# A decoder layer on one core: LayerNorms on VectorE, a rearranged first bound chain, slot tables for each engine, and TensorE products that nobody reads

**Profile.** How to read it: one execution, slowest core, us unless ns; L and a number is a source line. 1 busy time by engine, 2 the same in 40 slices (tenths; PEclk the granted TensorE clock), 3 DMA queues, 4 the chain that set the end, 5 groups by cost and what they waited for, 6 DMA issues and landing times. The chain is left out here.

```text
span 473.4 us, 5947 instructions
## 1 busy us (share of the span) xinstructions
PE 342.5 (72%) x1749; PEld 231.8 (49%) x1749; DVE 292.1 (62%) x840; ACT 263.0 (56%) x465; POOL 230.4 (49%) x275
## 2 busy tenths in 40 slices
PE   1417457859898699978899689870537889999460
PEld 0203233436465465645567455670327857768260
DVE  3478989956999799999983543528226302222055
ACT  3564746568877799848737556431324574554021
POOL 4425755534644557444452230724772745455434
PEclk9999965879999899999899997977556999999966
DMA  5999400000000000000000000110111231210343
GB/s 124 277 235 339 144 1 1 0 0 1 0 2 0 2 1 1 1 1 1 1 0 2 1 0 2 44 46 12 39 40 50 77 92 52 75 53 14 91 110 89
DMA packets 29472, 23.94 MB, mean 51 GB/s; under 512 B 5448, under 2 KB 23943, under 8 KB 29440
## 3 DMA queue, kind: packets, MB, share of 16 engines
q1 hardware_dynamic: 27048, 19.50, 14.7%
q0 software_dynamic: 2304, 4.04, 2.6%
q10 hardware_dynamic: 88, 0.03, 0.0%
HBM read 13.73 MB, written 10.52 MB: 51 GB/s over the span
## 5 line engine op out<-in xcount | busy, mean ns | idle before, releaser
L1072 POOL TENSOR_TENSOR yD<-yD,hc 128x512 f32<-128x512 f32 x64 | 84.3, 1317 | 103.5 <-DVE hc L537 97.9
L1398 PE MATMUL bank<-yD,w 128*128 128x512 f32 x128 | 71.9, 645 | 17.1 <-ACT hid L1202 16.6
L502 DVE TENSOR_TENSOR_SCAN h<-a,bank 128x512 f32<-128x512 f32 x64 | 77.8, 1215 | 1.4 <-DVE bank L489 0.4
L1407 PE MATMUL bank<-w,hid 128*128 128x128 f32 x512 | 74.6, 293 | 0.0
L1407 PEld LDWEIGHTS bank<-w,hid 128*128 128x128 f32 x512 | 68.6, 205 | 9.4 <-issue 6.1
L1389 PE MATMUL bank<-rows,selid 99*128 99x512 bf16 x128 | 47.4, 457 | 25.5 <-DVE hc L537 23.5
L1135 POOL DMA_INDIRECT y_rows<-yslot,dest x40 | 39.1, 977 | 30.7 <-DVE yslot L865 21.5
L489 DVE TENSOR_TENSOR bank<-bank,u 128x512 f32<-128x512 f32 x64 | 43.8, 684 | 14.5 <-PE bank L1389 14.2
L1202 ACT ACTIVATE hid<-bank,cols 128x512 f32<-128x512 f32 x64 | 43.4, 683 | 15.5 <-PE bank L1398 9.8
L1060 POOL DMA_INDIRECT slots_in<-xrow,posu x32 | 32.3, 1010 | 32.7 <-DVE locs L684 14.7
L1389 PEld LDWEIGHTS bank<-rows,selid 99*128 99x128 bf16 x128 | 12.8, 106 | 67.4 <-DVE hc L537 47.0
(11 more groups left out here) (235 smaller groups left out, 607.0 us busy)
## 6 DMA issues: line engine op xcount, KB each, us to landing
slots_in<-yslot SPq DMA_DIRECT2D x10, 258.0 KB, 5.7
xe_tok<-slots_in SPq DMA_DIRECT2D x8, 258.0 KB, 3.0
y_rows<-yslot SPq DMA_DIRECT2D x8, 256.0 KB, 5.0
x_tok<-in_x_dram SPq DMA_DIRECT2D x4, 256.0 KB, 3.9
w<-in_L_attn_up_w_dram SPq DMA_DIRECT2D x1, 1024.0 KB
yD<-y_rows SPq DMA_DIRECT2D x4, 256.0 KB, 4.4
xT<-y_rows SPq DMA_DIRECT2D x4, 256.0 KB, 5.9
out_dram<-acc SPq DMA_DIRECT2D x4, 256.0 KB, 2.3
```

The lines of the kernel that those rows point to most:

```text
L502: ins = v.tensor_tensor_scan(state_of(k), decay_of(k).rearrange("p j n -> p (j n)"), drive_of(k), 0.0, ALU.mult, ALU.add)
L1072: pool.tensor_tensor(grp(yD, g), grp(yD, g), read_of(k), ALU.add).then_inc(summed, 1)
L1398: pe.matmul(bank[UP_BANKS[f % 2]][:, 0:width(g)], w1[:, e, f * P:(f + 1) * P], grp(yD, g), start=True, stop=True).then_inc(up_ps, 1)
L1407: ins = pe.matmul(bank[DOWN_BANK][:, j * P:(j + 1) * P], hid[:, m % 2, f, j * P:(j + 1) * P], w2[:, e, f, :], start=(f == 0), stop=(f == F ...
```

**Old kernel.**

| what | before |
|---|---|
| time, median of 3 runs | 478.12 us (476.91 to 478.14) |
| the profiled execution: its time, its span | 475.2 us, 473.4 us |
| busy: PE, DVE, ACT, POOL | 342.5, 292.1, 263.0, 230.4 us |
| first scan of the states starts | 31.11 us |
| granted TensorE clock, mean; 100 to 300 us | 0.887; 0.93 to 0.97 |
| the same, 320 to 340 us; 340 to 360 us | 0.63; 0.50 |
| PE busy from 320 to 360 us (attention of the last group) | 12.6 of 40 us |

**Task.**

```python
# x: (16, 128, 128) f32, ctx: (16, 128, 64) f32; 2048 tokens of 128 values
def recurrence_and_mixture(x):            # of layernorm(x)
    delta = softplus(x @ Wd + bd); Bm = x @ WB + bB; Cm = x @ WC + bC; A = -exp(A_log)   # 16 states
    for t in range(128):
        bar_A = exp(minimum(delta_t * A, 2.0)); bar_B = clip(delta_t * B_t, -2.0, 2.0)
        h = clip(bar_A * h + bar_B * x_t, -100.0, 100.0)
        y_t = sum(h * C_t) + x_t * D_param
    routing = softmax(y @ Wr + br)         # 4 experts, the first one taken
    out = y + top1_w * (silu(y @ up_w[e] + up_b[e]) @ down_w[e] + down_b[e])
    return layernorm(out) * ln_w + ln_b
def attention(q_in, ctx):                  # of layernorm(x), one head, softmax(q k^T) v
    ...
def mixture_of_8(x):                       # of layernorm(x), two experts for each token,
    ...                                    # capacity 640 slots for each expert, first choices first
    return layernorm(x + combined) * ln_gamma + ln_beta
x = x + recurrence_and_mixture(layernorm(x))
x = x + attention(layernorm(x), ctx)
x = x + mixture_of_8(layernorm(x))
```

**Change tried.** Three kinds of edits. First, each engine gets slot numbers of its own for every step (`PRE`, `MIX`, `KV`, `ATT` and further tables), and TensorE sends the row of C for a unit ahead of the work around it, not behind the work of the slot before. Second, chains are built differently: the first group's B and C rows go through a bank of their own, GpSimd splits them, VectorE copies them, adds the softplus and multiplies by |x|; the first group's LayerNorm and three LayerNorms of groups 2 and 3 (`HERE`) are applied by VectorE, from the mean itself; VectorE and not GpSimd prepares the input of every inverse root. Third, TensorE gets 48 products into a free bank, bf16, 99 rows by 512 columns, within the last group's attention; nobody reads them. Most of the tables, the changes of wait targets and the callers that only take another argument are left out here.

```diff
+PRE = [
+    {"DVE": {5: -11, 11: -5, 12: -4, 14: -2, 0: -16},
+     "POOL": {5: -11, 7: -9, 8: -8, 11: -5, 15: 1},
+     "ACT": {1: -15, 2: -14, 3: -13, 4: -12, 6: -10, 7: -9, 11: -5},
+     "PE": {2: -14, 3: -13, 4: -12, 7: -9, 10: -6, 12: -4, 13: -3}},
+    {"DVE": {5: 6, 11: 10, 12: 12, 14: 14, 0: 0},
+     "POOL": {5: 5, 7: 7, 8: 7, 11: 8, 15: 16},
+     "ACT": {1: 2, 2: 2, 3: 2, 4: 4, 6: 8, 7: 7, 11: 10},
+     "PE": {2: 0, 3: 3, 4: 4, 7: 7, 10: 7, 12: 12, 13: 11}},
...
+ATT = [
...
+    {"DVE": {0: 86, 2: 87, 3: 87, 4: 88, 9: 91, 13: 92, 14: 96, 17: 100, 19: 100, 22: 104},
+     "POOL": {0: 84, 3: 87, 5: 90, 13: 94, 14: 96},
+     "ACT": {1: 86, 4: 90, 5: 89, 6: 90, 10: 93, 11: 97, 14: 96, 15: 98, 18: 101},
+     "PE": {5: 90, 6: 90, 7: 93, 11: 93, 12: 94, 15: 98, 16: 101, 20: 101}},
+]
+PLACES = {1: 77, 2: 86, 3: 100}
+FIRSTS = [76, 76, 76, 77, 77, 77, 78, 78, 86, 86, 87, 87, 101, 101, 103, 104]
+SECONDS_SLOT = 87
+SECONDS = [87, 87, 89, 89, 90, 90, 90, 90, 90, 90, 95, 95]
+EARLY_SLOT = 102
+LAST_SLOT = 104
+FC = [7, 8, 9, 10, 11, 12, 13, 14]
+DECAYS = [-4, 0, 2, 6, 12, 15, 20, 25, 28, 32, 36, 40, 44, 48, 52, 56]
+HERE = (2, 3)
+
+
+def pre_at(k, step, engine):
+
+    return next((p for p in range(PG) if PRE[p][engine][step] == k), None)
+
...
 
+        def row_bank(p):
+
+            return PRE_BANK if p else DOWN_BANK
...
+        def wait_normed(engine, k, g):
+
+            if ("normed", k, g) in at:
+                engine.wait_ge(dve_done, at["normed", k, g])
+            else:
+                engine.wait_ge(normed[k], g + 1 if k else g)
+
         @block.vector
...
                 v.wait_ge(dve_done, n[0])
+                root_input(sl, k, g)
+
+            def root_input(sl, k, g):
+
+                do(v.tensor_scalar_add(vpe[:, sl], mv[:, sl, 1], EPS))
+                do(v.tensor_scalar_mul(nmr[:, sl], mv[:, sl, 0], -1.0))
                 at["stats", k, g] = n[0]
 
+            def center_here(k, g, sl, dst, src):
+
+                v.wait_ge(rstd_done[k], g + 1)
+                v.wait_ge(dve_done, n[0])
+                for i in range(sl.start, sl.stop):
+                    do(v.tensor_scalar(dst[:, i, :], src[:, i, :], mv[:, i, 0:1], rstd[:, i:i + 1],
+                                       ALU.subtract, ALU.mult))
+                at["normed", k, g] = n[0]
+
+            def scale_here(g):
+
+                v.wait_ge(ld_affine, 16 * N_AFFINE)
+                for i in tiles_of(g):
+                    do(v.scalar_tensor_tensor(acc[:, i, :], acc[:, i, :], mv[:, i, 0:1], affine[:, 0, :],
+                                              ALU.subtract, ALU.mult))
+                at["scaled", g] = n[0]
+
+            def add_here(g):
+
+                v.wait_ge(rstd_done[1], g + 1)
+                v.wait_ge(biased[1], pre_of(g) + 1)
+                v.wait_ge(dve_done, at["scaled", g])
+                for i in tiles_of(g):
+                    do(v.scalar_tensor_tensor(x_tok[:, i, :], acc[:, i, :], rstd[:, i:i + 1], x_tok[:, i, :],
+                                              ALU.mult, ALU.add))
+                at["normed", 1, g] = n[0]
+                v.wait_ge(dve_done, n[0])
+
             def add_normed(g):
 
+                if g in HERE:
+                    add_here(g)
+                    return
                 v.wait_ge(normed[1], g + 1)
                 v.wait_ge(ld_affine, 16 * N_AFFINE)
                 w = affine[:, 0, :].unsqueeze(1).to_broadcast([P, SIZES[g], P])
...
                 link(v.tensor_tensor(bcm[:, :, 0:2 * NS],
-                                     bank[PRE_BANK][:, 0:GT * 2 * NS].rearrange("p (j s) -> p j s", j=GT),
+                                     bank[row_bank(g)][:, 0:GT * 2 * NS].rearrange("p (j s) -> p j s", j=GT),
                                      bbc_b[:].unsqueeze(1).to_broadcast([P, GT, 2 * NS]), ALU.add))
                 at["bc", g] = n[0]
                 link(v.tensor_reduce(bcm[:, :, 2 * NS], bcm[:, :, 0:NS], AX.X, ALU.max,
                                      apply_absolute_value=True))
                 at["bcmax", g] = n[0]
-                if g:
-                    return
-                link(v.tensor_copy(parts[:, :, 0:NROW], bcm[:]))
-                link(v.tensor_tensor(rem[:], bcm[:], parts[:, :, 0:NROW], ALU.subtract))
-                link(v.tensor_copy(parts[:, :, NROW:2 * NROW], rem[:]))
-                link(v.tensor_tensor(bcm[:], rem[:], parts[:, :, NROW:2 * NROW], ALU.subtract))
-                link(v.tensor_copy(parts[:, :, 2 * NROW:3 * NROW], bcm[:]))
-                at["parts", g] = n[0]
+
+            def first_rows():
+
+                v.wait_ge(rows_ps, 1)
+                do(v.tensor_copy(rows[:, 0, :], bank[row_bank(0)][0:3 * NROW, 0:GW // 2].bitcast(BF16)))
+                at["rows", 0] = n[0]
+
+            def add_softplus():
+
+                v.wait_ge(sp_ln, 1)
+                v.wait_ge(relu_done, 1)
+                v.tensor_tensor(quad(delta, 0), quad(delta, 0), z1[:], ALU.add).then_inc(delta_done, 1)
 
             def bound_drive(g):
 
+                if g == 0:
+                    add_softplus()
                 v.wait_ge(bmax_ps, g + 1)
                 v.wait_ge(delta_done, g + 1)
...
                 at["boundmax", g] = n[0]
+                if g == 0:
+                    v.wait_ge(dve_done, n[0])
+                    v.wait_ge(absx_done, 1)
+                    link(v.tensor_tensor(z2[:], z2[:], absx[:], ALU.mult))
 
             def bound_state(g):
 
                 v.wait_ge(amax_done, g + 1)
-                v.wait_ge(w_done, g + 1)
+                if g:
+                    v.wait_ge(w_done, g)
                 v.wait_ge(dve_done, at["boundmax", g])
                 link(v.tensor_tensor_scan(hb[:], am[:].rearrange("p j n -> p (j n)"), z2[:], 0.0,
...
                     v.wait_ge(ld_x[0], 16)
                     ln_stats(x_tok, quads(0), 0, 0)
-                if k == PRE0 + 1:
+                    center_here(0, 0, quads(0), xn, x_tok)
+                if k == FIRST_SLOT + 1:
                     decays()
-                    for p in range(1, PG):
-                        v.wait_ge(ld_x[p], 16)
-                    ln_stats(x_tok, slice(GT, TILES), 1, 0)
-                if (g := pre_at(k, 5)) is not None:
+                    v.wait_ge(ld_x[1], 16)
+                    ln_stats(x_tok, quads(1), 1, 0)
+                if (g := pre_at(k, 5, "DVE")) is not None:
...
                 pool.wait_ge(dve_done, at["stats", k, g])
-                pool.tensor_scalar_add(vpe[:, sl], mv[:, sl, 1], EPS).then_inc(root_done, 1)
-                pool.tensor_scalar_mul(nmr[:, sl], mv[:, sl, 0], -1.0).then_inc(root_done, 1)
-                roots[0] += 2
-                pool.wait_ge(root_done, roots[0])
-                pool.tensor_tensor(rstd[:, sl], vpe[:, sl], nhalf[:, 0:sl.stop - sl.start], ALU.pow
-                                   ).then_inc(root_done, 1)
+                root = pool.tensor_tensor(rstd[:, sl], vpe[:, sl], nhalf[:, 0:sl.stop - sl.start], ALU.pow)
+                if (k, g) == (0, 0) or k in (1, 2, 3) and g in HERE:
+                    root.then_inc(rstd_done[k], 1)
+                    return
+                root.then_inc(root_done, 1)
                 roots[0] += 1
                 pool.wait_ge(root_done, roots[0])
...
                 pool.wait_ge(dve_done, at["bcmax", g])
                 part(0, bcm).then_inc(split_step, 1)
-                pool.wait_ge(split_step, 4 * g - 3)
+                pool.wait_ge(split_step, 4 * g + 1)
                 rest(rem, bcm, 0).then_inc(split_step, 1)
-                pool.wait_ge(split_step, 4 * g - 2)
+                pool.wait_ge(split_step, 4 * g + 2)
                 part(1, rem).then_inc(split_step, 1)
-                pool.wait_ge(split_step, 4 * g - 1)
+                pool.wait_ge(split_step, 4 * g + 3)
                 rest(bcm, rem, 1).then_inc(split_step, 1)
-                pool.wait_ge(split_step, 4 * g)
+                pool.wait_ge(split_step, 4 * g + 4)
                 part(2, bcm).then_inc(parts_done, 1)
 
...
+                if (g := pre_at(k, 4, "PE")) is not None:
+                    o = claim(row_bank(g), (dve_done, at["bc", g]))
...
-                    o = claim(PRE_BANK, (rows_done, g + 1))
-                    if g:
-                        pe.wait_ge(parts_done, g)
-                    else:
-                        pe.wait_ge(dve_done, at["parts", g])
+                if (g := pre_at(k, 7, "PE")) is not None:
+                    o = claim(row_bank(g), (rows_done, g) if g else (dve_done, at["rows", 0]))
+                    pe.wait_ge(parts_done, g + 1)
...
+            def keep_busy(n, seen=None):
+
+                if seen:
+                    pe.wait_ge(*seen)
+                for _ in range(n):
+                    pe.matmul(bank[UP_BANKS[0]][:], selid[:, 0:1].to_broadcast([3 * NROW, P]), rows[:, 0, :],
+                              start=True, stop=True)
 
...
                     ins.then_inc(v_ps, 1)
```

(141 more changed lines are left out.)

163 lines of the change are left out of this document (92 added, 71 removed).

**Outcome.** Faster: a run takes 3.5% less time than it did.

The changed kernel takes 461.34 us (median of 10 runs, 457.08 to 462.97) against 477.17 us (10 runs, 473.31 to 478.23) for the kernel before, timed beside it: ratio 0.9651, 95% interval 0.9612 to 0.9690, about 16 us faster.

The account below looks back on a forecast made before the run. Single chains were taken to bound the stretches before the recurrence and behind the last mixture, VectorE the recurrence; 5 + 2.5 + 6.5 = 14 us off 478.1 gave 464.1, called 464.5 us, between 456 and 472.

Parts of the forecast that it names:

- The second: In the recurrence: moving orders between slots returns 2.5 us of the 14.2 us VectorE waited for broadcast rows.
- the third, the tail: Behind the last mixture: LayerNorms some 5 us and TensorE's clock about 4 us, counted as 6.5 us because of GpSimd's scatters.
- The first chain: Before the recurrence: own bank for B/C rows, GpSimd splits, VectorE normalising and bound product save 5 us before the first scan.
- The slots: In the recurrence: moving orders between slots returns 2.5 us of VectorE's 14.2 us wait for broadcast rows.
- The clock: In the tail's attention: unread products keep TensorE at its higher level, worth about 4 us of the real products.
- The feared way to a slower time: In the recurrence: a badly placed order blocks broadcasts, 0.3 us in each of 64 units, 19 us; 490 us; slower 0.06.

**Why the prediction was right.**

The prediction gave 464.5 us, between 456 and 472, from a sum of 14 us; 461.3 us and a ratio of 0.9651 were measured. The total and the direction were right. The main cause that the runs show is the shorter chain ahead of the first scan: 5.5 us between the two traces, and 7.3 us when it is put back. Of the three terms of the sum this one was right in mechanism and place. The second had the wrong reason, and the third, the tail, was more than twice too large. That the total still came out is in part luck: the tail gave 4 us less than expected, the scans and the first mixture 5.9 us where 2.5 were counted, and 2.1 us came behind the first late rows, where nothing was.

The first chain was said to bring 5 us ahead of the first scan. Right: the first scan started at 25.61 us in place of 31.11. That the gain reaches the end was shown by putting the first group's preparation back alone: the first scan moved to 32.65 us, and the kernel took 468.6 us against 461.3, 7.3 us for 7.0 at the start.

The slots were said to return 2.5 us of the 14.2 us for which VectorE waited for the broadcast rows. Wrong in the reason. That wait rose to 18.5 us. With the slots of all steps and the place of the row of C put back, and only the count of the last choices left ahead of the transposes of the early rows, the kernel took 460.6 us, ratio 0.9646, as fast as the changed one. The new slots do act: counted from the first scan, the 49th of the 64 comes 6.5 us earlier than with the old ones (2.7 to 6.5 us in the five traces with new slots), and the first mixture ends 4.4 us sooner after the last scan, but the last 16 scans take 64.8 us in place of 55.7, at a granted clock of 0.84 in place of 0.97.

What the placement is worth as a whole lies in the order of two steps in TensorE's queue, which the prediction did not read. With the early rows put ahead of the count, as before, and nothing else changed, the kernel took 468.9 us, ratio 0.9802, 7.6 us more: the count stood 5.6 us behind its ready input, the late scatters went out later, TensorE then waited 3.4 us for the late rows, and behind that wait the first late products took 5.3 us at the lower clock in place of 3.7. But this is what the order costs in the changed kernel, with eight unread products in the same place, and not what it brought. In the kernel before, the choices were ready at 358.67 us and counted at 360.83, TensorE waited 0.88 us for the late rows, and the first late products took 3.7 us. From the ready choices to the first late rows it took 19.8 us there, 18.7 us with the count first and no unread products, and 19.1 us in the changed kernel. So the order brought about 1.2 us, of which the unread products take 0.4 back.

The tail was said to give 6.5 us: 5 from three LayerNorms, 4 from the clock, less what the scatters hold back. It gave 2.5. The step that failed is that ScalarE's pass of 1.66 us was on the chain and VectorE's 1.2 us would replace it. VectorE has 3.5 us of place arithmetic in its queue between the halves of the first norm, and about as much ahead of the second's last pass; before, ScalarE's pass ran beside it, and VectorE waited only 0.29 us for the first one. From the last step of their statistics to the next step behind them the three norms took 5.62, 4.47 and 4.24 us before and 6.30, 5.40 and 3.25 us after: 0.6 us more together, not 5 less. The third, which has no such work beside it, gained 1.0 us, so three like it would have given 3 us and not 5. From the end of the first mixture to the second norm's transposes it took 11.94 us before, 13.55 us after and 11.24 us with the norms put back on ScalarE; the whole tail is 54.5 and 54.65 us with either. By its median the kernel with the norms back is 3.2 us slower (464.6 us), so whatever they are worth lies ahead of the last group's attention; intervals of 0.9672 to 0.9762 and 0.9612 to 0.9690 overlap, and this stays probable rather than shown.

The clock was said to be kept high by the unread products, worth 4 us. Half right: from the second norm's transposes to the last step of the third norm's statistics it took 12.7 us with them, and 15.1 us both before and without them, so they bring 2.4 us there. The scores took 1.16 us in place of 2.08, but the first projection took 2.03 us with them and 2.07 without, and the last eight delayed the count by 1.0 us, so the whole tail is 2.0 us shorter with them. In the time of the whole kernel (462.3 us without them, ratio 0.9715, interval 0.9652 to 0.9779) they are not resolved.

The sum from before to after, as far as it is supported by the traces: 5.5 us from the first chain, and 2.5 in the tail (2.4 from the products, 1.0 from the third norm, 0.8 from the order of the count less the products ahead of it, minus 1.6 for the piece with the first two norms). The 2.1 us behind the first late rows all fall into the last 24 us, and 1.1 of them behind the start of VectorE's last pass, where only that pass and the stores of the result are left; no run shows why. The 5.9 us of scans and first mixture are open: perhaps 3 of them come from the norms of earlier groups, and single executions differ by as much there. The inputs of the inverse roots, which moved from GpSimd to VectorE for all LayerNorms, were not undone alone, nor was the place of the row of C.

The feared way to a slower time, a badly placed order that blocks every unit of the scans, did not occur as a whole: scans and first mixture took 284.4 us against 290.3. The last 16 scans, 9.2 us slower with the new slots, are a small case of it.

**What to carry to other kernels.**

Where nothing overlaps, as ahead of the first scan here, durations from the rows can be summed and the gain arrives whole. Where two steps stand in one engine's queue, look at which of them can be ready first: one that waits for a transfer belongs behind one whose result starts the next transfer. What putting one step back costs in the new kernel is not what it brought: compare the same wait in the trace of the old kernel before it is added to a sum. And before a pass is moved off an idle engine, look at what the new engine has in its queue at that moment; a pass that ran beside other work is free, and on the busy engine it is not.

**What the runs showed of the hardware.**

A cast of 128 x 132 values on VectorE took 1.24 us in the kernel before, beside an addition of 1.26 us on GpSimd, and 0.23 us when GpSimd was idle, here in the kernel with the first group's preparation put back:

```profile
17.37 0.23 DVE L524 CAST parts<-bcm 128x132 bf16<-128x132 f32 x1
```

The scan of the bound took 2.21 us beside a GpSimd addition and 1.23 us alone. The Trainium skill, "SBUF — State Buffer", section "SBUF: two separate sides", says that GpSimd's operation and one of VectorE that has two inputs in SBUF, or runs in a mode with two ports, hold a shared pair of ports in turn, each for its whole instruction, while the other one blocks. By that rule the traces agree: the cast started 0.1 us behind GpSimd's addition and ended 0.1 us after it, and the scan, which started 0.1 us behind an addition of 1.26 us, took 1.0 us longer than alone. That the cast ran in such a mode no trace shows.

Fifteen unread products in 311.75 to 321.3 us, with a gap of 4.07 us between the sixth and the seventh, did not hold the clock: it was granted 0.92 at 311 to 314 us and 0.50, the lower level of 1.2 GHz, from 314 to 326 us. With products in nearly every microsecond from 323.6 us on it read 1.00 from 329 us, and 0.50 again from 338 to 347 us.

The same program part, from the first scan to the end of the first mixture, took 281.6, 284.4 and 288.3 us in three kernels that do the same there (without the unread products, the changed kernel, and with the early rows first). Some of the clock dips in it differ from one execution to the next (the granted clock from 75 to 100 us was 0.92, 0.93 and 0.73 in the three), and they set how finely a part of this kernel can be measured; the one in the last 16 scans came in all five traces with the new slots.
